# A four-layer graph network on one core: the order of the first layer's loads

### What is the reference?

```python
def _L0_gnn_ref(x, adj_matrix, weight):
    n = adj_matrix.shape[0]
    deg = jnp.sum(adj_matrix, axis=1)
    dinv = (deg + 1.0) ** (-0.5)
    aug = dinv[:, None] * (adj_matrix + jnp.eye(n)) * dinv[None, :]
    return jax.nn.relu(aug @ x @ weight)
...
x = _layernorm(x + _L0_gnn_ref(x, adj, L0_gnn_weight), axis=-1)
x = _layernorm(x + _L1_gnn_ref(x, adj), axis=-1)
x = _layernorm(x + _L2_gnn_ref(x, adj, adj, ...), axis=-1)
x = _layernorm(x + _L3_gnn_ref(x, adj, ...), axis=-1)
```

### Which lines change?

The first part of the transposed rows moves from ScalarE's queue to SyncE's, behind row block 0. The first column block comes in two transfers of six tiles each, with a semaphore each. Row block 2 is issued ahead of the loop, and in the loop each column pair is issued ahead of the even row block of its step. Each odd row block 2p + 1 waits until the columns of step 2p - 2 have been split. The parts of transposed rows for steps 8 to 11 and 12 to 15 are issued at p = 3 and 5 in place of 2 and 4, and behind row block 2p in place of 2p + 1. ScalarE's queue issues the weight ahead of the identity. TensorE multiplies x by the weight for step 2 at the end of step 0 and not after its fourth tile.

```diff
@@ column_landed
                 p = j // 2
-                eng.wait_ge(col_in[p % 2], (p + 1) // 2 * 16)
+                eng.wait_ge(col_in[p % 2], (p // 2 + 1) * 16)
@@ sync
-            def first_columns(j):
-
-                sp.dma_start(column_block(j), col_blocks[:, 0:HELD, j, :]).then_inc(first_col_in[j], 16)
+            def first_columns(j, lo, hi, landed):
+
+                sp.dma_start(column_block(j)[:, lo:hi, :], col_blocks[:, lo:hi, j, :]).then_inc(landed, 16)
...
             rows(0)
-            first_columns(0)
+            transposed_rows(0)
+            first_columns(0, 0, HELD // 2, first_col_in[0])
+            first_columns(0, HELD // 2, HELD, col_in[0])
             sp.wait_ge(row_in[0], 16)
             rows(1)
-            first_columns(1)
+            first_columns(1, 0, HELD, first_col_in[1])
             transposed_rows(1)
+            rows(2)
             for p in range(1, TILES // 2):
-                rows(2 * p)
                 column_pair(p)
+                if p > 1:
+                    rows(2 * p)
+                if p in (1, 3, 5):
+                    transposed_rows({1: 2, 3: 3, 5: 4}[p])
+                sp.wait_ge(col_lo, 2 * p)
                 rows(2 * p + 1)
-                if p in (1, 2, 4):
-                    transposed_rows({1: 2, 2: 3, 4: 4}[p])
@@ scalar
+            act.dma_start(w0_sb[:, :, :], w0).then_inc(w0_in, 16)
             act.dma_start(ident[:, :], ident_in).then_inc(ident_in_sem, 16)
-            act.dma_start(w0_sb[:, :, :], w0).then_inc(w0_in, 16)
-            act.dma_start(XT[:, :, 0:XT_PARTS[0][1] * P], xT[:, :, 0:XT_PARTS[0][1] * P]).then_inc(xT_in[0], 16)
@@ first_columns_hi
                     column_landed(act, 0)
+                else:
+                    act.wait_ge(col_in[0], 16)
@@ tensor, held sums
-                    if i == 3 and j + 2 < TILES:
+                    if i == (3 if j else HELD - 1) and j + 2 < TILES:
                         transformed(j + 2)
```

### What did one profiled run look like?

The page is one execution under the profiler, slowest core; times in us unless marked ns, Lnnn a source line. Parts: engine busy times, 40 slices in busy tenths (PEclk is TensorE's granted clock), DMA queues, the critical chain, the costliest instruction groups (busy, mean ns, idle before and its releaser), DMA issues.

```text
span 505.2 us, 9440 instructions
## 1 busy us (share of the span) xinstructions
PE 479.3 (95%) x3254; PEld 443.7 (88%) x3254; DVE 344.4 (68%) x667; ACT 246.1 (49%) x369; POOL 133.2 (26%) x278
## 2 busy tenths in 40 slices
PE   2888999999999999999999999999999999999992
PEld 1788999999888999999979888999988999998891
DVE  2668988799898888898445566545566554566643
ACT  3567776768555665665434342333333333333230
POOL 1211211035155466556310111101111110111112
PEclk9999999999999999999999999999999999999997
DMA  8999999980336244334202220222222022222000
GB/s 284 367 391 387 381 387 394 417 339 1 108 143 249 94 158 166 114 138 166 84 0 84 86 95 16 79 94 93 93 93 71 29 87 93 93 93 95 12 10 25
DMA packets 27313, 77.20 MB, mean 153 GB/s; under 512 B 1936, under 2 KB 18576, under 8 KB 20368
## 3 DMA queue, kind: packets, MB, share of 16 engines
q1 hardware_dynamic: 26432, 75.12, 41.0%
q10 hardware_dynamic: 848, 1.64, 0.9%
HBM read 74.66 MB, written 2.10 MB: 152 GB/s over the span
## 4 chain that ended last, share of the span: by engine, by line
PE 87%; DMA 6%; DVE 2%; SPq 1%; issue 1%; ACT 1%; POOL 1%; POOLq 0%; DVEq 0%
PE psum L1344 13%; PE psum L1505 6%; PE psum L1506 6%; PE psum L1507 6%; PE psum L1404 6%; PE psum L1405 6%; PE psum L1406 6%; PE psum L1493 6%; DMA column_pairs<-adjT_dram 5%; PE psum L1279 3%; PE psum L1283 3%; PE psum L1281 3%; PE psum L1528 3%; PE psum L1342 2%; PE psum L1340 2%; PE psum L1341 2%
## 5 line engine op out<-in xcount | busy, mean ns | idle before, releaser
L801 ACT ACTIVATE part_hi<-psum 128x512 fp32r<-128x512 f32 x64 | 36.7, 597 | 87.1 <-PE psum L1493 86.6
L1505 PE MATMUL psum<-opA_hi,part_hi 128*128 128x256 f32 x256 | 75.6, 295 | 0.3 <-DVE ysum L1096 0.3
L1344 PE MATMUL psum<-X,incidences 128*128 128x256 f32 x320 | 74.7, 379 | 0.1
L1506 PE MATMUL psum<-opA_lo,part_hi 128*128 128x256 f32 x256 | 72.3, 283 | 0.0
L1507 PE MATMUL psum<-opA_hi,part_lo 128*128 128x256 f32 x256 | 72.3, 283 | 0.0
L1344 PEld LDWEIGHTS psum<-X,incidences 128*128 128x128 f32 x320 | 58.2, 190 | 7.0 <-ACT X L685 0.5
L1279 PE MATMUL psum<-opA_hi,keyT_hi 128*128 128x256 f32 x192 | 57.1, 298 | 4.3 <-DVE opA_lo L881 4.3
L1404 PE MATMUL psum<-keyT_hi,q_hi 128*128 128x512 f32 x128 | 54.4, 425 | 0.0
L1283 PE MATMUL psum<-opA_hi,keyT_lo 128*128 128x256 f32 x192 | 54.4, 283 | 0.0
L1281 PE MATMUL psum<-opA_lo,keyT_hi 128*128 128x256 f32 x192 | 54.3, 283 | 0.0
L1405 PE MATMUL psum<-keyT_lo,q_hi 128*128 128x512 f32 x128 | 50.4, 394 | 0.0
(11 more groups left out here) (192 smaller groups left out, 1190.5 us busy)
## 6 DMA issues: line engine op xcount, KB each, us to landing
raw<-adjT_dram SPq DMA_DIRECT2D x16, 1024.0 KB, 4.8
raw<-adj_dram SPq DMA_DIRECT2D x16, 1024.0 KB, 4.9
column_pairs<-adjT_dram SPq DMA_DIRECT2D x7, 1536.0 KB, 12.4
X<-adj_dram SPq DMA_DIRECT2D x8, 1024.0 KB, 12.2
incidences<-adj_dram SPq DMA_DIRECT2D x8, 1024.0 KB, 12.9
X<-adjT_dram SPq DMA_DIRECT2D x2, 1024.0 KB, 10.8
X<-x_dram SPq DMA_DIRECT2D x2, 1024.0 KB, 10.8
incidences<-adjT_dram SPq DMA_DIRECT2D x2, 1024.0 KB, 8.6
```

Source lines behind the costliest of these rows:

```text
L1344: last = nc.tensor.matmul(acc_weighted[s], inc[s][:, j * P:(j + 1) * P], X[:, j, :], start=j == 0, stop=j == TILES - 1)
L1505: nc.tensor.matmul(attended, hi, opA_hi[:, j, :], start=j == 0, stop=False)
L1506: nc.tensor.matmul(attended, hi, opA_lo[:, j, :], start=False, stop=False)
```

### What were the times without the change?

| | |
|---|---|
| median of three runs | 507.78 us |
| the profiled execution, its own time | 506.98 us |
| its span in the trace | 505.2 us |
| TensorE (PE) busy | 479.3 us, 95% of the span |
| VectorE (DVE) busy | 344.4 us, 68% |
| ScalarE (ACT) busy | 246.1 us, 49% |
| GpSimd (POOL) busy | 133.2 us, 26% |
| bytes moved | 77.20 MB, 153 GB/s over the span |

### Faster or slower?

About level: a run takes 0.36% more time than it did.

The changed kernel takes 510.19 us (median of 20 runs) against 507.75 us for the kernel before (median of 20 runs beside it); the ratio is 1.0036, 95% interval 1.0021 to 1.0050. The change makes the kernel slower by about 1.8 us (0.0036 x 507.75; the two medians differ by 2.4 us).

A forecast was written before the change was run, and what follows sets the result against it. Layer 0's first 50 us were taken as bound by load order, then TensorE alone. Transposed rows (1.3 us) and row block 7 held back (up to 2.7) gave 4.0: 507.78 - 4.0 = 503.8 us, range 501.0 to 507.0.

The forecast's parts named there:

- Moving it behind the pair gains nothing by itself.: Layer 0, loads for step 6: row block 6 must still land for the step, so its place behind the pair gains 0.
- Step 6 at 47.2 us, 4.0 us sooner: Layer 0: step 6, at 51.21 us before, starts at about 47.2 through reordered loads, and 4.0 us come off the end.
- 1.3 us for 0.5 MB of transposed rows moved back: Loads ahead of step 6: transposed rows go behind row block 6, worth 1.3 us at 390 GB/s.
- holding row block 7 back: Loads ahead of step 6: row block 7 no longer shares the queues with pair 3, worth up to 2.7 us.
- ready at 42.7 us: TensorE before step 6: from a first step at about 11.6 us, six steps of 5.18 us would end at 42.7.
- The start: Start of layer 0: TensorE's first wait, 9.7 us for transposed rows, shrinks by about 2 us; not added to the 4.0 us.
- the 1.4 us wait: Start of layer 0: TensorE's second wait for transposed rows, 1.4 us, goes with the later multiplication.
- The way to the other side: Layer 0: row block behind its pair lands too late, TensorE waits 1.2 us in five step pairs, about 509.8 us; slower: 0.09.

The follow-up runs named there:

- the new start alone: Kernel before, plus first transposed rows behind row block 0, first columns in two transfers, weight ahead of identity, step 2's multiplication after step 0; loop unchanged: 508.42 us, ratio 1.0014.

### Why was the prediction wrong?

**The main cause.** 503.8 us were forecast, 4.0 us fewer than before, and 510.19 measured, by the ratio 1.8 us more than before. So two things are to be explained: a gain that did not come and a loss that was not counted on.

The loss is the order of two loads. The change issues each even row block (1024 KB) behind its column pair (1536 KB, the columns of two steps), so the row block is the load that lands last for its step, and the longer work hangs on it: ScalarE must sum it before it splits the columns. From the last landing to TensorE's start it is 5.74 us (steps 4 and 8 of the changed kernel) where it was 4.38 us behind a pair (step 6 before). The moment of the last landing does not make up for it. The DMA engines are full either way and the bytes are the same: for step 8 GpSimd sees the pair at 56.57 us before and ScalarE the row block at 56.75 us after; for step 10 it is 67.24 and 67.22 us. So the 1.4 us are taken from TensorE's margin. At step 4 this shows first: it starts at 41.07 instead of 40.15 us, though its row block landed at 35.33 us, sooner than the pair before (35.84). Step 6 is level again, since its last load came 1.9 us sooner; from step 8 on TensorE is late, by 0.90 us there, and it comes to layer 1 at 125.16 instead of 123.51 us.

Put back ahead of the pair, with all the rest of the change kept, the row block cost nothing: ratio to the kernel before 0.9985 (95% interval 0.9966 to 1.0004), against 1.0036 (1.0021 to 1.0050) with the change whole. Issued behind the same wait as the pair, but ahead of the pair's transfer, it cost nothing either (0.9982, 0.9962 to 1.0002). Moved behind its pair in the kernel before, alone, it cost 1.0045 (1.0025 to 1.0064); in the one trace of that kernel step 4 is 1.22 us late, and most of the rest of the 3.10 us lost is a stretch at 1.2 GHz behind TensorE's longer wait. The order of the two transfers is the cause, not the time at which the row block may start.

**"Moving it behind the pair gains nothing by itself."** This is the step that failed on the side of the loss. The prediction took row block 6 behind its pair as neutral, since both must land for the step. It counted bytes up to the last landing and left out what follows the landing: the 4.38 us it read were those behind a pair, and behind a row block there are 5.74.

**Step 6 at 47.2 us, 4.0 us sooner.** This is the step that failed on the side of the gain; it could not have come even with the order right. The sum was 1.3 us for 0.5 MB of transposed rows moved back and up to 2.7 us for holding row block 7 back. The last load of step 6 did land sooner, but by 1.9 us: it was seen at 45.01 us in the changed kernel and at 44.96 us with the row block put back, against 46.90 before. Holding row block 7 back was worth nothing there: without that wait the load was seen at 44.84 and 44.88 us. With the new start alone it came at 46.33 us; the 1.4 us that are left are close to the 1.3 us put on the transposed rows, but no run moved those alone.

TensorE could not use even the 1.9 us. Step 4 started at 40.15 us before, and two steps of 5.18 us end at 50.51; only the wait of step 6, 51.21 - 50.51 = 0.7 us by these steps (0.47 us by the trace, which counts from the modelled end of the last matmul), stood between. The prediction let TensorE be ready at 42.7 us, as if the waits at steps 2 and 4 (2.09 and 1.57 us) were gone. They stood in the 4.3 us in four waits for split operands that it had read; it used only the last. In the changed kernel step 2 starts at 28.01 us (28.00 before), step 4 at 41.07. With the row block ahead again the rest of the change shows what there was to win: step 4 at 39.76 us, no wait behind it, and layer 1 at 122.42 instead of 123.51 us, 1.1 us in that trace, which the runs cannot tell from nothing (ratio 0.9985, interval up to 1.0004).

**The start.** That step 0 would come about 2 us sooner and the 1.4 us wait would go was nearly right: 12.29 instead of 13.65 us, and the wait is gone. That this is not to be added to the sum was right: the new start alone measured 1.0014 (0.9994 to 1.0034), for step 2 waits for its pair as before.

**The way to the other side.** The prediction named, with a chance of 0.09 for a slower kernel, the mechanism that came true, a row block that lands too late behind its pair, with 1.2 us in each of five pairs of steps, 509.8 us in all. Its size there was wrong: from step 8 to step 10 and from 10 to 12 TensorE lost 0.10 and 0.36 us, and 0.90 us were lost by step 8. Before, ScalarE had waited up to 1.4 us a step for TensorE; that slack (7.1 us between 45 and 100 us before, 1.2 us with the change) takes up most of the later work. That 509.8 lies close to the measured 510.19 us is luck: the loss was not 6 us, and the 4.0 us set against it were not won. What it held for the reason, an odd row block sharing the queues, is not it: without the wait of the odd row blocks, so with another sharing, the kernel stayed at 1.0047 (1.0025 to 1.0068).

**A rival in the trace: the clock.** In the changed kernel's profiled execution TensorE runs step 2 at 1.2 GHz after a wait of 2.32 us. That isn't the cause of its loss: without the odd row blocks' wait one profiled execution had step 2 at half clock and another at full clock, and step 4 started at 41.04 and 41.10 us; the late row block hides it. With the new start alone step 2 was slow too (0.66 from 28 to 32 us), and the kernel measured 1.0014 (0.9994 to 1.0034).

### What carries over to other kernels?

When two loads must both land for a step and the queues are full, their order need not move the last landing much; it decides which work comes after it. Here the two orders, with all else equal, put the last landing at 35.36 and 35.45 us for step 4 and at 45.01 and 44.96 us for step 6; only behind that, when buffers came free later, did it come 1.0 and 2.0 us later (steps 8 and 10). Load first what has the longer work behind it, and price a swap by the chain from the last landing to the engine that binds (here 5.74 against 4.38 us), not by bytes alone. The Trainium skill, DMA: Bandwidth & Descriptors, Rules for kernel authors, advises to issue a load early, compute, and wait late, so that its fixed setup cost overlaps; here the traces agree as far as the overlap goes: the sum of row block 8 (1.9 us) ran before the pair landed (52.44 against 55.79 us) where the row block came first, and behind the last landing (56.75 us) where it came second. A fixed setup cost no run here shows. And before an expected gain is booked at the last wait of a chain, the earlier waits of the binding engine tell how soon it could have been there.

### What was not expected of the hardware?

A wait of TensorE at the same place was followed by the lower of its two clock levels in some profiled executions and not in others. Before step 2 the wait was 2.32 us in the changed kernel and the granted clock then 0.50; it was 2.34 us with the even row block put back, and the clock stayed at 1.00. With the odd row blocks' wait taken out, one execution fell (2.31 us) and another didn't (2.32 us): one kernel shows both. The Trainium skill, TensorE: Matmul & The Clock Gate, What's actually happening, says that the window in which activity is judged runs freely and isn't reset when a kernel starts. Equal waits with unequal outcomes in one kernel fit that; no run here shows the window itself.

The same happens at the end. In its last 10 us TensorE waits for layer norms and the clock falls; the granted clock of the kernel before and then of the changed one (us, PE busy, clock, DMA share, GB/s):

```profile
496.00:498.00 2.00, 1.03 (x5) 1.00 0.00 0
498.00:500.00 2.00, 0.70 (x3) 0.56 0.23 74
```

```profile
498.00:500.00 2.00, 1.41 (x4) 0.66 0.00 0
500.00:502.00 2.00, 1.11 (x3) 0.50 0.23 74
```

The last four matmuls took 1.30 us before and 2.07 us after. They took 2.07 us as well with the new start alone, and 1.18 and 2.08 us in two executions of one kernel, the one without the odd row blocks' wait, so it varies without any change to the kernel. From their start to the end of the span it was 7.8 us (505.2 - 497.40) and 9.4 us (508.4 - 499.03), which is the 1.6 us by which the two spans differ more than layer 0 does.
